# A fused edge-filter, window-attention and mixture-of-experts kernel: attention scores in blocks of 64 rows by 128 columns, sums gathered by transfers

## The chip, the cores and the metric

The kernel runs on one NeuronCore of a Trainium2 chip. The metric is the time of the whole program on the device, in microseconds, as a median of runs. The engines are named as in the profile: PE is TensorE (PEld its weight loads), DVE is VectorE, ACT is ScalarE, POOL is GpSimd, SP is SyncE, which here only issues DMA transfers.

## The reference

For each of 16 images of 256 x 256 pixels a 384 x 256 token matrix is made: 256 rows of edge strength and 128 rows of given text. One transformer layer follows, with 16 heads of 16 channels, a causal window of 64 tokens and ALiBi slopes, and then a router over 8 experts (two per token) beside one shared expert.

```python
gray = einsum('bchw,c->bhw', x, (0.2989, 0.587, 0.114))
edge = abs(conv2d(gray, scharr)).sum(axis=filters) / 2            # two filters
h = concatenate([edge, txt], axis=1)                              # 16 x 384 x 256
n1 = layernorm(h)
q, k, v = split(n1 @ qkv_w.T + qkv_b)                             # 16 heads of 16
s = q @ k.T * HEAD_DIM ** -0.5 + slope[head] * (m - n)            # row n, column m
s = where((m <= n) & (n - m < 64), s, -inf)
h = h + (softmax(s) @ v) @ proj_w.T + proj_b
n2 = layernorm(h)
h = h + sum over the 2 chosen of 8 experts(n2) * score + shared_expert(n2)
```

## The kernel before, in words

The program has two stages. The first goes over the 16 images and ends with each token's row sent to a list of its experts; the second runs the experts over tiles of 256 such rows and then adds up the outputs. Only the first is touched. Every engine has its own program, written out by hand in order; they meet only at semaphores (`wait_ge`), so an instruction that waits holds up all that stands behind it on its engine. `images` (L282) runs `body(i, ...)` of each engine for i = 0 to 15. Each `body` mixes four images: attention of image i, the front of image i+1 (edges, norm1, projections), the grey image of i+2, and the rest of image i-1 and i-2 (output projection, norm2, routing).

Attention of one image goes in four quarters q = 0 to 3 (`QUADS`), with four heads in each; a head's 16 channels lie in one 32-row strip g of the partitions, and the parity of q says which half of the strip (a multiplication by `parity` zeroes the other half). Values are split in a high and a low 16-bit part to keep accuracy. A quarter runs through these steps:

- `smax` (PE, L516): for each head the mask and slopes `mask_a` are laid in a PSUM bank through a product with the identity, and high query times high key is added.
- `row_max` (DVE, L1162): maxima of each row, for two heads at a time. The result `mx` lies beside constants for the slopes.
- `max_turn` (PE, L536) transposes `mx`, and `augment` (DVE, L1174) writes `aug_r`: the low part of the queries, and in the free half of each strip the negated maxima and positions. This write is the mark by which the prediction measures a quarter.
- `masks_and_first`, `scores` (PE, L559, L570): scores again, now transposed (columns on partitions), in a first step with high keys, a second with low keys, a third with `k_a` and `aug_r`, in which slopes and maxima enter. Blocks are 128 columns by 192 rows. Two steps of three heads stand ahead of the wait for `aug_r`.
- `softmax_exp` (ACT, L896): four exponentials of 512 columns, each released by its own head's scores.
- `attend` (PE, L585): the exponentials times the values into bank 4 and times ones (`ones_v`) into bank 5, so that each row's sum lies beside its values. After two quarters `row_sums` (ACT, L903) makes 1/sum as exp(-ln), `normalise` (DVE, L1181) multiplies, `ao_high` (ACT, L911) and `ao_low` (POOL, L1542) split the result for the output projection.

Other steps that matter. POOL's body (L1588) has, in this order: `k_aug(i, 1)`; for i < 8 half of a split of expert weights; `ao_low(i-1, 1)`; the other half and the fetch of the next weights (`weights_in`, up to i = 6); `to_gray(i+2)`; `plus_bias(i+1)`; `gray_low(i+2)`; `scatter(i-2)`; `ao_low(i, 0)`; `shared_bias(i-1)`; `k_aug(i+1, 0)`. ACT's body (L937) has `gray_high(i+2)` (L816), which waits for `to_gray`, behind exp(1) and `root`, and ahead of `norm1_rows(i+1)` and exp(2). PE transposes the norm1 rows (`front_x`) ahead of the turn of quarter 2. DVE's body (L1297) has the routing of images i-1 and i-2 between the quarters. SP's body (L383) loads text and pixels, stores the grey image and reads it back in strips, and stores the outputs of image i-1.

## Time and profile before

| | us |
|---|---|
| median of 3 runs (1275.73 to 1276.5) | 1276.49 |
| profiled execution | 1278.93 |
| its span | 1277.2 |
| PE busy | 1098.8 (86%) |
| DVE busy | 878.3 (69%) |
| ACT busy | 699.4 (55%) |
| POOL busy | 592.6 (46%) |

The span is the time from the first to the last instruction of the profiled execution. Busy times count an engine's instructions, overlapped ones once. Images are worked on until about 700 us, the experts run from about 750 us on, and between lies a short stretch of bookkeeping. In views of time a row gives start, duration, engine, line, operation, what it writes and reads, and in brackets how long its engine had been idle and for whom; "x4" joins instructions of one kind that follow each other.

### The profile page before, as it was taken

To read this page: it belongs to the slowest core of one execution; us is meant where nothing else is said; L and a number is where in the kernel's file an instruction comes from. 1 tells how busy PE (TensorE), PEld (TensorE's weight loads), DVE (VectorE), ACT (ScalarE), POOL (GpSimd) and SP (SyncE) were. 2 spreads that over 40 slices of the span, in tenths; PEclk is the share of its full clock that TensorE was granted. 3 is DMA by queue.
4 is the path that set the end of the run, shared out by engine and by line. 5 is a ranking of instruction groups with operands and counts; after the bars stand their busy time and mean duration, and the time that the engine had idled before them with its cause. 6 is when DMAs were issued, how large, how long until landed. Compare 5 with 4: busy or idle time off the path is not lost.

```text
span 1277.2 us, 39399 instructions
## 1 busy us (share of the span) xinstructions
PE 1098.8 (86%) x13738; PEld 828.3 (65%) x13739; DVE 878.3 (69%) x2263; ACT 699.4 (55%) x1601; POOL 592.6 (46%) x636
## 2 busy tenths in 40 slices
PE   2758988788889999999999239999999999999997
PEld 1435655555556666666666228999999999866665
DVE  4535778877888788887787526666666666657776
ACT  2434565556456666666664116666666666544443
POOL 5556577767856565555543311111111111167765
PEclk9969999999999999999999659999999999999999
DMA  8542354345323332233310242222222222347665
GB/s 233 126 116 61 107 143 113 106 124 148 97 83 117 116 93 78 78 103 116 92 52 27 83 148 76 84 82 82 82 82 82 82 82 82 109 152 218 209 209 166
DMA packets 115564, 141.75 MB, mean 111 GB/s; under 512 B 11210, under 2 KB 94962, under 8 KB 115442
## 3 DMA queue, kind: packets, MB, share of 16 engines
q1 hardware_dynamic: 90226, 85.59, 21.8%
q0 software_dynamic: 25216, 54.46, 15.8%
q8 instruction: 85, 1.39, 0.5%
q14 instruction: 37, 0.30, 0.1%
HBM read 92.41 MB, written 52.47 MB: 113 GB/s over the span
## 4 chain that ended last, share of the span: by engine, by line
PE 56%; ACT 12%; DVE 12%; POOL 10%; issue 6%; DMA 3%; SPq 1%; ACTq 0%; DVEq 0%; POOLq 0%
PE ps L260 14%; PE ps L262 14%; PE ps L261 14%; ACT prob L901 4%; PE ps L555 3%; PE ps L546 3%; PE ps L595 3%; ACT xn L856 2%; DVE mx L1171 2%; PE ps L737 2%; POOL stage L1568 2%; POOL w_h L1569 2%; ACT k_a L893 1%; DVE x L1199 1%; PE ps L496 1%
## 5 line engine op out<-in xcount | busy, mean ns | idle before, releaser
L901 ACT ACTIVATE prob<-ps 128x512 f32<-128x512 f32 x256 | 131.9, 601 | 127.6 <-PE ps L555 127.6
L260 PE MATMUL ps<-xe_h,w_h 128*128 128x256 f16 (+1 forms) x672 | 184.6, 275 | 1.3 <-DVE xe_l L1421 1.3
L997 ACT ACTIVATE u<-ps,bias 128x256 f32<-128x256 f32 (+3 forms) x216 | 106.9, 495 | 143.0 <-PE ps L262 142.1
L262 PE MATMUL ps<-xe_h,w_l 128*128 128x256 f16 (+1 forms) x672 | 184.2, 274 | 0.0
L261 PE MATMUL ps<-xe_l,w_h 128*128 128x256 f16 (+1 forms) x672 | 184.2, 274 | 0.0
L1416 DVE TENSOR_TENSOR hT_l<-hs,hT_h 128x256 f16<-128x256 f32 (+3 forms) x216 | 98.0, 454 | 122.3 <-ACT hs L1006 119.2
L1507 POOL TENSOR_TENSOR one_p<-zero 128x1 f32<-128x1 f32 x103 | 21.9, 213 | 344.7 <-DVE yo L1428 306.5
L1409 DVE SCALAR_TENSOR_TENSOR prd<-ps,bias,u 128x256 f32<-128x256 f32 (+3 forms) x216 | 110.3, 510 | 41.8 <-ACT u L997 27.6
L260 PE MATMUL ps<-w_h,hT_h 128*128 (+3 forms) x480 | 131.3, 274 | 8.2 <-DVE hT_l L1416 7.8
L262 PE MATMUL ps<-w_h,hT_l 128*128 (+3 forms) x480 | 130.7, 272 | 0.0
L261 PE MATMUL ps<-w_l,hT_h 128*128 (+3 forms) x480 | 130.5, 272 | 0.0
L1171 DVE TENSOR_REDUCE mx<-ps 128x4 f16<-128x768 f32 x128 | 122.1, 954 | 0.0
L1651 POOL DMA_INDIRECT yg<-ys_scratch,idxc x96 | 100.2, 1044 | 31.5 <-issue 31.3
L1005 ACT ACTIVATE hT_h<-prd 128x256 f16<-128x256 f32 (+3 forms) x216 | 94.2, 436 | 36.2 <-DVE prd L1409 36.2
L1557 POOL DMA_INDIRECT xs_scratch<-xn,idx x96 | 94.6, 986 | 26.9 <-issue 25.4
L546 PE MATMUL ps<-mask_t,ident_h 128*128 128x512 f16 x256 | 92.3, 402 | 4.7 <-DVE mx L1171 4.7
L595 PE MATMUL ps<-prob,v_pad 128*32 128x192 f32 (+1 forms) x1536 | 92.8, 313 | 1.3 <-ACT prob L901 1.3
L1006 ACT ACTIVATE hs<-prd 128x256 f32<-128x256 f32 (+3 forms) x216 | 91.8, 425 | 0.0
L595 PE MATMUL ps<-prob,ones_v 128*32 128x192 f32 (+1 forms) x1536 | 91.2, 309 | 0.0
L1526 POOL TENSOR_TENSOR k_a<-k_a,aug_k 128x768 f16<-128x768 f16 x32 | 52.4, 1638 | 76.4 <-ACT k_a L893 76.3
L1179 DVE TENSOR_TENSOR aug_r<-q_l,ps 128x384 f16<-128x384 f16 x64 | 35.5, 554 | 73.5 <-PE ps L540 73.5
L1545 POOL TENSOR_TENSOR aoT_l<-aof,aoT_h 128x384 f16<-128x384 f32 x32 | 29.1, 911 | 117.0 <-ACT aoT_h L914 117.0
(217 smaller groups left out, 3095.4 us busy)
## 6 DMA issues: line engine op xcount, KB each, us to landing
xg<-xs_scratch SPq DMA_DIRECT2D x56, 256.0 KB, 3.0
ys_scratch<-yo POOLq DMA_DIRECT2D x56, 256.0 KB, 2.9
strip<-gray_scratch SPq DMA_DIRECT2D x96, 144.0 KB
xin<-in_x_dram SPq DMA_DIRECT2D x32, 384.0 KB, 4.7
h_scratch<-h SPq DMA_DIRECT2D x16, 384.0 KB, 2.4
x_scratch<-x SPq DMA_DIRECT2D x16, 384.0 KB, 3.3
x2c<-x_scratch SPq DMA_DIRECT2D x16, 384.0 KB, 3.5
h1c<-h_scratch SPq DMA_DIRECT2D x16, 384.0 KB, 3.3
```

Source lines behind the costliest of these rows:

```text
L260: nc.tensor.matmul(out_ap, lh, rh, start=start, stop=False)
L261: nc.tensor.matmul(out_ap, lh, rl, start=False, stop=False)
L262: return nc.tensor.matmul(out_ap, ll, rh, start=False, stop=stop)
L546: nc.tensor.matmul(ps[:, g, :], ident_h[:, :], mask_t[:, :], start=True, stop=False, skip_group_check=True)
L595: last = nc.tensor.matmul(ps[32 * g:32 * g + 32, bank, j * P:j * P + w], lhs, prob[:, q % 2, g, j * SPAN:j * SPAN + w], start=q % 2 == 0 a ...
L901: nc.scalar.activation(prob[:, q % 2, g, :], ps[:, g, :], ACT.Exp).then_inc(s["exp"], 1)
L997: nc.scalar.activation(u3[0:m, o, 0:width], ps[0:m, 2 * o, 0:width], ACT.Identity, bias=bias).then_inc(s[nm + "u3"], 1)
L1171: nc.vector.tensor_reduce(out[:, 1:T], ps[:, g:g + 2, P:P + 2 * SPAN].rearrange("p g (t w) -> p t g w", t=2), AX, ALU.max).then_inc(s["mx" ...
L1409: nc.vector.scalar_tensor_tensor(prd[0:m, o, 0:width], ps[0:m, 2 * o + 1, 0:width], bias, u3[0:m, o, 0:width], ALU.add, ALU.mult).then_inc ...
L1416: nc.vector.tensor_tensor(hT_l[0:m, par, c, 0:width], hs[0:m, o, 0:width], hT_h[0:m, par, c, 0:width], ALU.subtract).then_inc(s[nm + "hl"], 1)
L1557: nc.gpsimd.indirect_dma_start(out=xs_d, out_offset=bass.IndirectOffsetOnAxis(ap=idx[:, t, k:k + 1], axis=0), in_=xn2[:, par, t, :], in_of ...
L1651: nc.gpsimd.indirect_dma_start(out=yg[:, par, t, k, :], out_offset=None, in_=ys_d, in_offset=bass.IndirectOffsetOnAxis(ap=idxc[:, par, t, ...
```

## The change

Score blocks are now 64 columns (half a tile, `HALF`) by 128 rows, two of them stacked on the partitions, so that a head takes 384 instead of 512 columns of a bank; masks, exponentials and row maxima shrink with it. `max_turn`'s result goes to the 128 columns that come free. All three score steps stand behind the wait for `aug_r`, and one semaphore count per quarter releases the exponentials. `v_pad` holds ones where it held zeros, so one product gives values in one half of a strip and sums in the other; the two blocks of a row go to banks 4 and 5, `low_part` (ACT) copies the one and `total` (DVE) adds the other. Sums and values then lie in each other's halves, and `swap` (SP) brings them beside each other with 16 SBUF-to-SBUF transfers for each two quarters. `row_sums`, `normalise` and `ao_high` stand later in their programs. The low queries are made once for both parities from PSUM (`q_low`, two calls for each image instead of four), the scale sits in the weights, and the edges' absolute values are taken in the sum on DVE instead of ACT.

```diff
+            def swap(n, ch):                                   # SP
+                sp.wait_ge(s["sum"], 4 * n + 2 * ch + 2)
+                need(sp, s["lnd"], 2 * n + ch)
+                need(sp, s["aof"], 2 * n + ch)
+                for g in range(G):
+                    lo, hi = slice(32 * g, 32 * g + HD), slice(32 * g + HD, 32 * g + 2 * HD)
+                    for dst, src in ((den[lo, :], sums[hi, 0, :]), (den[hi, :], sums[lo, 1, :]),
+                                     (num[lo, :], sums[lo, 0, :]), (num[hi, :], sums[hi, 1, :])):
+                        sp.dma_start(dst, src).then_inc(s["swap"], 16)
             def body(i, par, back1, back2, last):              # SP
                 ...
                     load_x(i + 2)
+                if back1:
+                    swap(i - 1, 1)
                 if after_next(i):
                     gray_out(i + 2)
+                swap(i, 0)
+                if after_next(i):
                     strips(i + 2)
                 ...
             def smax(n, q):                                    # PE
+                for at, g in enumerate(ORDER):
+                    need(pe, s["exp"], 16 * n + 4 * q - 3 + at)
+                    (masks of head g: 128 and 256 columns)
+                for t in range(T):
+                    for f in range(2):
+                        n0 = t * P + HALF * f
+                        lo = max(0, n0 - WINDOW)
+                        for g in ORDER:
+                            (64 rows n0.. x up to 128 columns lo.., into partitions HALF * f)
+                last.then_inc(s["smax"], 1)
+            def masks_and_turn(n, q):
+                pe.wait_ge(s["mx"], 8 * n + 2 * q + 1)
+                masks((2, 3))
+                pe.wait_ge(s["mx"], 8 * n + 2 * q + 2)
+                masks((0, 1))
+                (turn of mx into columns N:512 of banks 0 to 2)
             def scores(n, q):
+                pe.wait_ge(s["aug"], 4 * n + q + 1)
+                pe.wait_ge(s["k_au"], 2 * n + c + 1)
+                for step in range(3):
+                    for j in range(T):
+                        for f in range(2):
+                            m0 = j * P + HALF * f
+                            w = min(P, N - m0)
+                            for g in ORDER:
+                                (64 columns m0.. x w rows, into partitions HALF * f)
+                last.then_inc(s["st"], 1)
             def attend(n, q):
+                need(pe, s["sum"], 4 * n + q)
                 pe.wait_ge(s["exp"], 16 * n + 4 * q + G)
+                (for j, f, g: v_pad[HALF * f:.., j, head] x prob[HALF * f:.., g], bank 4 + f)
             def low_part(n, q):                                # ACT
+                act.wait_ge(s["av"], 4 * n + q + 1)
+                need(act, s["swap"], 256 * (2 * n + q // 2))
+                nc.scalar.copy(sums[:, q % 2, :], ps[:, 4, 0:N]).then_inc(s["low"], 1)
             def row_sums(n, ch):
-                act.wait_ge(s["av"], 4 * n + 2 * ch + 2)
+                act.wait_ge(s["swap"], 256 * (2 * n + ch + 1))
             def body(i, par, back1, back2, last):              # ACT
                 ...
                 if back1:
+                    low_part(i - 1, 3)
+                softmax_exp(i, 0)
+                low_part(i, 0)
+                if back1:
                     row_sums(i - 1, 1)
-                softmax_exp(i, 0)
                 if back1:
                     ao_high(i - 1, 1)
-                if not last:
-                    edge_abs(i + 1, 0)
-                    edge_abs(i + 1, 1)
                 softmax_exp(i, 1)
                 ...                                            # root, gray_high(i + 2), norm1_rows(i + 1)
-                row_sums(i, 0)
+                low_part(i, 1)
                 ...                                            # xt_high, softmax_exp(i, 2), norm2_rows, q_high
-                ao_high(i, 0)
+                row_sums(i, 0)
                 if not last:
                     k_mask(i + 1, 0)
+                low_part(i, 2)
                 if back1:
                     x2_high(i - 1)
                 softmax_exp(i, 3)
+                ao_high(i, 0)
                 if back1:
                     gate_exp(i - 1)
             def total(n, q):                                   # DVE
+                dve.wait_ge(s["low"], 4 * n + q + 1)
+                nc.vector.tensor_tensor(sums[:, q % 2, HALF:N], ps[:, 5, HALF:N], sums[:, q % 2, HALF:N], ALU.add).then_inc(s["sum"], 1)
             def body(i, par, back1, back2, last):              # DVE, without the steps that stay
                 k_low(i, 1)
+                q_low(i, 1)
                 row_max(i, 0)
+                total(i - 1, 3)
                 augment(i, 0)
-                normalise(i - 1, 1)
-                q_low(i, 0, 1)
                 row_max(i, 1)
+                total(i, 0)
                 augment(i, 1)
+                normalise(i - 1, 1)
-                q_low(i, 1, 0)
                 row_max(i, 2)
+                total(i, 1)
                 augment(i, 2)
-                normalise(i, 0)
-                q_low(i, 1, 1)
                 k_low(i + 1, 0)
+                q_low(i + 1, 0)
                 row_max(i, 3)
+                total(i, 2)
                 augment(i, 3)
+                normalise(i, 0)
-                q_low(i + 1, 0, 0)
             # POOL
-            nc.gpsimd.memset(v_pad[:, :, :, :], 0.0).then_inc(s["vz"], 1)
+            nc.gpsimd.memset(v_pad[:, :, :, :], 1.0).then_inc(s["vz"], 1)
```

Lines in round brackets without code stand for the products that they describe.

## Rows read from the trace of the kernel before

**Rows 1.** Busy times of two stretches, one early and one late image.
```profile
core 0: us, PE busy (x) PEld busy (x) DVE busy (x) ACT busy (x) POOL busy (x), PEclk, DMA share, GB/s
271.00:315.00 44.00, 35.57 (x587) 24.17 (x585) 32.70 (x88) 23.86 (x49) 31.51 (x31) 0.96 0.43 112
475.00:513.00 38.00, 35.21 (x598) 23.87 (x598) 31.23 (x89) 24.54 (x51) 22.14 (x20) 1.00 0.32 98
```
**Rows 2.** DVE in time: first marks of images 1, 7, 8 and 14.
```profile
101.75 0.56 DVE L1179 TENSOR_TENSOR aug_r<-q_l,ps 128x384 f16<-128x384 f16 x1 [1.34 <-PE ps L540]
...
365.87 0.56 DVE L1179 TENSOR_TENSOR aug_r<-q_l,ps 128x384 f16<-128x384 f16 x1 [0.98 <-PE ps L540]
...
405.19 0.55 DVE L1179 TENSOR_TENSOR aug_r<-q_l,ps 128x384 f16<-128x384 f16 x1 [0.98 <-PE ps L540]
...
636.71 0.55 DVE L1179 TENSOR_TENSOR aug_r<-q_l,ps 128x384 f16<-128x384 f16 x1 [0.98 <-PE ps L540]
```
**Rows 3.** Image 8 in time: ACT, POOL and the marks of quarters 1 and 2.
```profile
409.18 0.53 ACT L914 CAST aoT_h<-aof 128x384 f16<-128x384 f32 x1
409.79 0.91 POOL L1545 TENSOR_TENSOR aoT_l<-aof,aoT_h 128x384 f16<-128x384 f32 x1 [5.25 <-ACT aoT_h L914]
...
415.18 0.56 DVE L1179 TENSOR_TENSOR aug_r<-q_l,ps 128x384 f16<-128x384 f16 x1 [0.44 <-PE ps L540]
...
415.69 1.51 POOL L1521 TENSOR_TENSOR xin<-xin 128x512 f32<-128x512 f32 x1
...
418.97 0.60 ACT L819 CAST gray_hl<-xin 128x512 f16<-128x512 f32 x1
420.21 1.58 ACT L856 ACTIVATE xn<-h,nmr,nwt 128x256 f32<-128x256 f32 x3 [0.63 <-DVE nmr L1131]
...
423.92 0.55 DVE L1179 TENSOR_TENSOR aug_r<-q_l,ps 128x384 f16<-128x384 f16 x1 [0.44 <-PE ps L540]
```
**Rows 4.** Image 5 in time: POOL's split and ACT's grey copy.
```profile
281.40 0.91 POOL L1545 TENSOR_TENSOR aoT_l<-aof,aoT_h 128x384 f16<-128x384 f32 x1 [2.29 <-ACT aoT_h L914]
...
297.46 0.62 ACT L819 CAST gray_hl<-xin 128x512 f16<-128x512 f32 x1 [5.76 <-POOL xin L1521]
```
**Rows 5.** ACT in time, quarters 2 to 3 of image 8.
```profile
425.32 2.06 ACT L901 ACTIVATE prob<-ps 128x512 f32<-128x512 f32 x4 [1.37 <-PE ps L555]
...
429.03 1.58 ACT L856 ACTIVATE xn<-h,nmr,nwt 128x256 f32<-128x256 f32 x3 [0.76 <-DVE nmr L1131]
...
433.56 0.78 ACT L919 CAST x<-ps 128x768 f16<-128x768 f32 x1
```
**Rows 6.** DVE in time: routing scores, low parts and row maxima of image 8.
```profile
399.41 0.17 DVE L1228 TENSOR_REDUCE rsum<-rex 128x3 f32<-128x24 f32 x1
...
401.19 0.62 DVE L1159 SCALAR_TENSOR_TENSOR k_l<-ps,bq,k_h 128x384 f16<-128x384 f32 x1
...
409.75 1.36 DVE L1153 SCALAR_TENSOR_TENSOR q_l<-qs,parity,q_h 128x384 f16<-128x384 f32 x1
...
412.26 0.42 DVE L1170 TENSOR_REDUCE mx<-ps 128x2 f16<-128x256 f32 x1
...
413.79 0.95 DVE L1171 TENSOR_REDUCE mx<-ps 128x4 f16<-128x768 f32 x1
```
**Rows 7.** PE in time, quarter 0 and masks of quarter 1, image 8.
```profile
406.83 0.33 PE L555 MATMUL ps<-aug_r,k_a 32*128 32x192 f16 x3
...
407.06 0.38 PE L555 MATMUL ps<-q_h,k_l 32*128 32x192 f16 x3
...
413.61 0.61 PE L546 MATMUL ps<-mask_t,ident_h 128*128 128x512 f16 x2 [0.37 <-DVE mx L1171]
```
**Rows 8.** Groups of the whole run: busy us, mean ns, idle before.
```profile
L595 PE MATMUL ps<-prob,ones_v 128*32 128x192 f32 (+1 forms) x1536 | 91.2, 309 | 0.0
```
**Rows 9.** SP's queue in time, and one issue group with us to landing.
```profile
7.49 0.27 SPq L358 DMA_DIRECT2D prob<-in_L_ffn_b_dram  x1
...
390.33 2.77 SPq L340 DMA_DIRECT2D strip<-gray_scratch  x6
...
h_scratch<-h SPq DMA_DIRECT2D x4, 384.0 KB, 2.4
```

## Prediction of the time after the change

> **What bounds the kernel now.** I read the busy table by stretches first. In 38 us of a late image TensorE is busy 35.2 us and in 44 us of an early one 35.6 us [rows 1]: the same work, so the 6 us that the early image is longer are a wait, and GpSimd (POOL) is the engine whose busy time differs, 31.5 against 22.1 us. Then I took one mark per quarter of an image, the write of `aug_r` on VectorE (DVE), and measured from mark to mark. One image takes (365.87 - 101.75) / 6 = 44.0 us for images 1 to 6, 39.3 us for image 7, and (636.71 - 405.19) / 6 = 38.6 us for images 8 to 13 [rows 2]. The four quarters are a ring through all engines: row maxima on DVE, turn on PE, `aug_r` on DVE, scores on PE, exponentials on ScalarE (ACT), the next row maxima. TensorE's 90% is work laid into the waits of that ring, with transposes and projections that themselves wait for ACT and POOL. So what counts is the ring's length, and which in-order queue joins it.
>
> One joining is visible. ACT's `gray_high` (L819) stands in front of the norm1 rows, and these in front of the transposes that PE does ahead of quarter 2's turn. In a late image `ao_low` starts on POOL at 409.79, the grey image is ready at 417.20, and ACT comes for it at 418.97: 1.8 us spare [rows 3]. In an early image POOL splits and fetches weights between the two; `ao_low` at 281.40, `gray_high` at 297.46, and ACT has stood idle 5.76 us for it [rows 4]. That idle time is the early images' extra length.
>
> **The change, part by part.** I take A for the end of a mark and walk each quarter to the next A.
>
> Scores. All 72 score products now come after `aug_r`; before, two of the three steps ran beside it for three heads. In the old code twelve score products start between 406.83 and 407.06, and in the same 0.23 us the fourth head's strip takes its 512 columns alone [rows 7]. So a strip needs 0.23 us per 512 columns, and 12 products in it cost 19 ns each. A step now has 704 columns per strip in 64-row blocks: if the two halves of a strip run one after the other, 3 x 704 / 512 x 0.23 = 0.95 us; if they overlap, half of that; by the count, 72 x 19 ns = 1.4 us. I take 0.95 us and 0.25 for drain and start, 1.2 us from A to the first exponential, bounds 0.7 (the halves overlap) to 1.65 (by the count).
> The Trainium skill (TensorE: Matmul & The Clock Gate, "Wait — 56ns, not 53.3ns?") says that start-to-start never falls below about 25 ns however few columns a product has. By that rule the three steps cost 72 x 25 ns = 1.8 us, not 0.95. The twelve starts in 0.23 us speak against it for products in different strips; no row shows 64-column tiles.
>
> Exponentials. Four of 512 columns take 2.06 us [rows 5]; at 384 columns 1.55 by proportion, 2.06 if width costs nothing. I take 1.7.
> Row maxima: 2.48 us from 412.26 to 414.74, of which the long ones 0.86 each at their spacing [rows 6]; the short ones go, so 1.8. From the last maximum to `aug_r` it took 0.44 [rows 3, 6]; now the masks of the second pair stand before the turn, 0.43 us for two at 512 columns [rows 7], 0.32 at 384: 0.75 in all.
> Products with ones, smaller masks, lower attend: TensorE work that goes. The ones products alone are 91.2 us busy over the run [rows 8]. I price them at nothing, since the ring and not PE sets the length; the faster rival below is their price.
> Low queries: two DVE passes instead of four, but both stand now in front of row maxima (quarters 0 and 3).
> `low_part` on ACT: 0.5 us each (a 384-column copy took 0.53 [rows 3]); `total` on DVE: 0.35 (256 columns took 0.42 [rows 6]). `total` waits for `low_part` and stands in front of `augment`.
>
> Transfers. 16 of 24 KB for each half image on SP's queue. A short one took 0.27 us to issue, strips 0.46 (six in 2.77), and a 384 KB store lands 2.4 us after issue [rows 9]. With a little between two I take 16 x 0.31 + 2.4 = 7.4 us from sum to landed, nearer the short one, which they resemble in size; the bounds are 16 x 0.27 + 2.4 = 6.7 and 16 x 0.46 + 3 = 10.4. Queued behind them on SP are the grey store and the strips, which the next image needs much later.
>
> Quarter 0 to 1. DVE went 6.5 us from mark to next row maxima (405.74 to 412.26), a low-query pass of 1.36 in it [rows 2, 6]. That pass goes: 5.15. Then 1.8 + 0.75 + 0.55 = 8.3 us; it was 10.0.
>
> Quarter 1 to 2, the step that decides. `normalise` of the image before is now behind quarter 1's `augment`, because its denominators come by transfer (sum at A - 0.9 of the quarter before, landed 7.4 later, two passes of 0.5: just ready). So `ao_high` is no longer behind exp(0) but ends 0.6 + 0.5 after quarter 1's mark, and `ao_low` on POOL starts at A + 1.2 (`ao_high` to `ao_low` was 0.61 start to start). In image 8 it started 4.05 us after quarter 0's mark; now 8.3 + 1.2 = 9.5 after it. POOL's order is untouched: everything behind `ao_low` moves by 5.4 us, against 1.8 spare. Late image: grey ready 7.41 later at A + 8.6, `gray_high` 0.55, norm1 rows 1.6: A + 10.75. From their end (421.79) to the next mark's end (424.47) it took 2.7 [rows 3]. Sum 13.4 us; it was 8.7. Early image: 16.06 instead of 7.41 [rows 4]: 22.1 us. No cover is left: `low_part(1)`, `total(1)`, the transposes and exp(2) all stand behind `gray_high`.
>
> Quarter 2 to 3. Scores 1.2, exp 1.7, then 1.65 from exp's end (427.38) to the norm2 rows, and 4.53 from these to `x2_high` [rows 5]. `ao_high` leaves that chain (-0.4), `row_sums` (+1.0) and `low_part` (+0.5) join it ahead of `total(2)`, 0.35, and `aug_r`, 0.55; `x2_high` follows. Sum 1.2 + 1.7 + 1.65 + 4.53 - 0.4 + 1.0 + 0.5 + 0.35 + 0.55 = 11.1; it was 8.7. The denominators' transfers start at about A - 0.7 and are in by A + 6.7, before ACT asks at A + 8.7.
>
> Quarter 3 to the next image. 1.2 + 1.7, `ao_high` 0.5, the small exponential 0.25, routing scores 1.8 (399.41 to 401.19) [rows 6], `k_low` and `q_low` 0.6 each, then 1.8 + 0.75 + 0.55: 9.75.
>
> A late image: 8.3 + 13.4 + 11.1 + 9.75 = 42.55, six of them +24 us. An early one 51.25, six of them +43.5. Image 7 has a weight split but no fetch, about +5.5. The last half image has nothing to hide its transfers: `low_part`, `total` and 7.4 us, +8. That is +81. The longer PE waits also lower its clock: the early stretch with its 5.8 us wait shows a granted clock of 0.96, the late one 1.00 [rows 1], that is, part of the time at 1.2 and not 2.4 GHz. The transposes, masks and scores behind the wait are on the ring; about 0.7 us for 13 images, +9. In all +90. The profiled execution took 1278.9 us (span 1277.2), 2.4 above the median of the runs, so 1369 there and **1367 us** as a median. The expert stage is untouched.
>
> **The rivals.**
> Faster: PE is the bound, the ring shortens with its work. For it: 35 of 38 us busy. Price: the 91.2 us of ones products gone, 1277 - 91 = about 1186. Against it: quarter 1 to 2 then waits for POOL, and no PE work shortens POOL's 7.41 us. The change is faster only from the point where the other three quarters, 29.1 us by the sum above, come under 25 us in late images and under 22 in early ones; the steps that stand in a row there are longer than that by the rows. 6%.
> Absorbed: quarters 0 and 3 shorten more than I allow (exp 1.55, overlapped scores, no idle DVE), some 4 us an image: 1367 - 14 x 4 = 1311. 10%.
> Slow transfers: 10.4 us each. Then `row_sums` is ready 2.2 us late for quarter 1 and 1 us late for quarter 3, +3.2 x 14: 1412. For it the strips' 0.46, against it the short one's 0.27. 12%.
> Start-bound scores, so that stacking two blocks buys nothing: 72 products at 19 ns are 1.4 us, +0.45 in quarters 2 and 3 of 15 images (quarter 0 is set by DVE, quarter 1 by POOL): 1380. For it: twice the products of before. Against it: the 19 ns may themselves be the strip's columns. 10%.
> At the 25 ns of the Trainium skill's page named above the same rival would come to +0.9 a quarter, 1394.
> Forecast as worked out: 60%, own range 1335 to 1390. The last 2% are no change.
>
> **How the numbers follow.** The range runs from the absorbed to the slow-transfer case, 1312 to 1412; outside lie the faster case and half of each end. A difference under 0.2% (2.5 us) can't be told from none here. Faster 0.06, same 0.02, slower 0.92.
>
> **What would show it.** ACT's wait at `gray_high` for POOL in every image from 1 to 13, about 4 us late and 13 us early (now six times, 30 us in total); `ao_low` some 9.5 us after quarter 0's mark; quarter 1 to 2 at 13 and 22 us; a granted clock below 1.00 in late images; SP issuing 16 transfers in 5 us; the stage before the expert tiles 90 us longer and the expert stage the same. It is wrong if `gray_high` finds its input ready in late images, or if score products take over 2 us a quarter, or if ACT waits for the transfers.

## The result, and the profile after

The changed kernel takes 1544.35 us (1543.0 to 1547.1) against 1276.49: ratio 1.210, 95% interval 1.208 to 1.212. The profiled execution took 1545.4 us. The direction was forecast, the size was not: 1367 forecast, range 1312 to 1412.

The page first: span and busy times, the granted clock in 40 slices, and the chain that ended last, by engine.

```profile
span 1543.7 us, 46056 instructions
...
PE 1071.4 (69%) x16810; PEld 812.6 (53%) x16811; DVE 874.3 (57%) x2163; ACT 682.6 (44%) x1633; POOL 583.7 (38%) x636
...
PEclk9777777777777777778788876569999999999999
...
PE 32%; SPq 22%; POOL 14%; DVE 10%; issue 9%; ACT 7%; DMA 6%; DVEq 0%; ACTq 0%; POOLq 0%
```

SP's queue is 22% of the chain that sets the end; it was 1% in the kernel before. Next the busy table by stretches: an early image, a late image, and the expert stage. The first two answer to [rows 1].

```profile
core 0: us, PE busy (x) PEld busy (x) DVE busy (x) ACT busy (x) POOL busy (x), PEclk, DMA share, GB/s
352.00:415.00 63.00, 35.25 (x785) 23.70 (x783) 32.77 (x85) 23.44 (x52) 31.29 (x32) 0.76 0.38 99
642.00:697.00 55.00, 34.93 (x789) 24.07 (x787) 32.56 (x83) 23.43 (x52) 21.26 (x19) 0.78 0.28 82
1010.00:1543.00 533.00, 503.94 (x4256) 429.32 (x4256) 334.15 (x760) 301.56 (x777) 154.66 (x224) 0.98 0.39 120
```

From the first expert product to the end it is 519 us in both kernels, so all of the loss lies ahead of that: the last mark comes 252 us later, and from there to the first expert product it takes 72 us instead of 58. An image has the same 35 us of TensorE time in it as before, now spread over 55 to 63 us instead of 38 to 44. Work went, but at a granted clock of 0.76 to 0.78 (1.00 is 2.4 GHz, 0.50 is 1.2) what is left takes longer: a 384-column projection product (`xT_h`, `qkvT_h`) took 0.33 us in most cases before and now takes 0.33 or 0.53, in the mean 0.44 where it was 0.35. No engine became busier; everything waits more. What ACT waits for, from 100 to 980 us (total, times, longest):

```profile
ACT prob L894 <- PE ps L582: 152.5, 55, 8.5
ACT sums L900 <- DMA num<-sums: 129.7, 15, 10.1
ACT gray_hl L819 <- POOL xin L1526: 107.6, 13, 13.3
ACT rd L906 <- DMA num<-sums: 58.2, 16, 13.7
```

The first row is the ring itself, exponentials that wait for scores (162.7 us over the whole run, 127.6 before). The third row is the wait that was forecast, in 13 images. The second and fourth are waits for the small transfers, and the second was in no sum of the prediction. Image 10 in time, all engines:

```profile
641.88 1.15 SPq L393 DMA_DIRECT2D den<-sums  x2
642.22 0.61 DVE L1177 SCALAR_TENSOR_TENSOR aug_r<-q_l,parity,ps 128x384 f16<-128x384 f16 x1 [0.37 <-PE ps L565]
642.89 0.36 PE L582 MATMUL ps<-q_h,k_h 32*64 32x128 f16 x24
643.07 0.42 PE L582 MATMUL ps<-q_h,k_l 32*64 32x128 f16 x24
643.30 0.40 PE L582 MATMUL ps<-aug_r,k_a 32*64 32x128 f16 x24
643.79 1.64 ACT L894 ACTIVATE prob<-ps 128x384 f32<-128x384 f32 x4 [4.76 <-PE ps L582]
...
652.27 1.22 SPq L393 DMA_DIRECT2D num<-sums  x2
654.84 0.48 ACT L900 COPY sums<-ps 128x384 f32<-128x384 f32 x1 [9.41 <-DMA num<-sums]
655.76 0.60 DVE L1177 SCALAR_TENSOR_TENSOR aug_r<-q_l,parity,ps 128x384 f16<-128x384 f16 x1
...
664.21 0.62 ACT L819 CAST gray_hl<-xin 128x512 f16<-128x512 f32 x1 [4.49 <-POOL xin L1526]
...
667.07 1.82 SPq L332 DMA_DIRECT2D gray_scratch<-gray_hl  x2
669.00 1.14 SPq L393 DMA_DIRECT2D den<-sums  x2
669.62 0.61 DVE L1177 SCALAR_TENSOR_TENSOR aug_r<-q_l,parity,ps 128x384 f16<-128x384 f16 x1 [2.41 <-PE ps L565]
...
678.93 1.22 SPq L393 DMA_DIRECT2D num<-sums  x2
681.45 0.52 ACT L906 ACTIVATE rd<-den 128x384 f32<-128x384 f32 x1 [2.92 <-DMA num<-sums]
684.34 0.60 DVE L1177 SCALAR_TENSOR_TENSOR aug_r<-q_l,parity,ps 128x384 f16<-128x384 f16 x1
...
686.25 1.64 ACT L894 ACTIVATE prob<-ps 128x384 f32<-128x384 f32 x4 [1.66 <-PE ps L582]
...
688.86 0.45 DVE L1234 TENSOR_TENSOR score<-rex,rinv 128x24 f32<-128x24 f32 x1
689.23 1.80 POOL L1544 TENSOR_TENSOR h<-h,sb2b 128x768 f32<-128x768 f32 x1
689.34 1.74 DVE L1235 TENSOR_TENSOR biased<-score,gb 128x24 f32<-128x24 f32 x1
691.00 1.63 POOL L1531 TENSOR_TENSOR k_a<-k_a,aug_k 128x768 f16<-128x768 f16 x1
691.12 1.61 DVE L1241 TENSOR_TENSOR cmp<-biased 128x64 f32<-128x64 f32 x1
...
697.08 0.62 DVE L1177 SCALAR_TENSOR_TENSOR aug_r<-q_l,parity,ps 128x384 f16<-128x384 f16 x1 [0.37 <-PE ps L565]
```

Three things are to be seen. Sixteen transfers take from 641.88 to 653.49 to issue, and their first reader starts 1.3 us later. That reader is not `row_sums` but `low_part(0)` (L900), because the sums' buffer is still being read. The second set stands on SP behind the grey store (667.07), which holds it for 1.8 us after `total` has ended (667.20), and `row_sums` (L906) waits for it. And where DVE's routing products meet GpSimd's long additions (L1544, L1531), a product of 0.18 us takes 1.74.

The clock can be read from the same image. One microsecond from the mark's end of quarter 0 and of quarter 3:

```profile
642.83:643.83 1.00, 0.82 (x73) 0.70 (x72) 0.96 (x4) 0.04 (x1) 0.00 (x0) 1.00 0.17 42
684.94:685.94 1.00, 0.95 (x72) 0.94 (x72) 1.00 (x2) 0.00 (x0) 0.00 (x0) 0.50 0.85 190
```

The 72 scores of quarter 0, with products on TensorE up to them, start within 0.6 us at 2.4 GHz; those of quarter 3, after 4.21 us in which TensorE stood idle, within 0.9 us at 1.2 GHz. From the mark's end to the first exponential it is 0.9 to 1.1 us in quarter 0 of images 1 to 13 and 1.3 us in quarter 3 of all of them.

The quarters, from `aug_r` to `aug_r` as in [rows 2], means over images 1 to 6 (early) and 8 to 13 (late), in us; the rows below the second are the experiments of the next section:

```
                          early: q0-1 q1-2 q2-3 q3-0  image | late: q0-1 q1-2 q2-3 q3-0  image
before                           10.6 13.5  9.6 10.3   44.0 |       10.0  8.8  8.8 11.0   38.6
forecast                          8.3 22.1 11.1  9.75  51.25|        8.3 13.4 11.1  9.75  42.55
after                            12.8 21.6 14.0 13.3   61.8 |       13.0 12.6 15.3 13.7   54.7
two transfers                     8.2 21.6 11.1 14.0   54.9 |        9.2 13.5 11.4 14.2   48.4
grey image first                 12.9 11.0 17.1 13.5   54.5 |       12.7 10.2 17.0 13.5   53.4
both                             10.1 10.2 12.8 14.0   47.0 |        9.9  8.6 11.0 14.3   43.8
second buffer for the sums        8.4 26.0 14.0 13.4   61.7 |        8.5 16.3 15.7 13.5   54.0
bias ahead of ao_low             13.2 21.7 14.0 10.9   59.8 |       13.3 12.9 14.9 10.9   51.9
all three                        10.6 10.7 12.3 12.6   46.3 |       10.0  9.1 10.9 10.9   40.9
```

### The profile page after: what moved, and what is told of

Same layout as the page of the kernel before. It is cut to its first block, busy times and chain, and to the rows that moved or that the text cites. A ratio compares the mean times of both kernels' runs of the same rounds, so it can differ in the third digit from the quotient of the medians.

```text
span 1543.7 us, 46056 instructions
## 1 busy us (share of the span) xinstructions
PE 1071.4 (69%) x16810; PEld 812.6 (53%) x16811; DVE 874.3 (57%) x2163; ACT 682.6 (44%) x1633; POOL 583.7 (38%) x636
## 3 DMA queue, kind: packets, MB, share of 16 engines
q0 software_dynamic: 25216, 54.46, 13.1%
## 4 chain that ended last, share of the span: by engine, by line
PE 32%; SPq 22%; POOL 14%; DVE 10%; issue 9%; ACT 7%; DMA 6%; DVEq 0%; ACTq 0%; POOLq 0%
SPq L393 20%; PE ps L261 10%; PE ps L263 9%; PE ps L262 9%; DMA num<-sums 4%; DVE mx L1169 2%; DVE biased L1235 2%; PE ps L737 2%; POOL hp L1538 2%; POOL stage L1573 1%; POOL w_h L1574 1%; POOL xin L1522 1%; POOL xin L1521 1%; PE ps L582 1%; ACT prob L894 1%
## 5 line engine op out<-in xcount | busy, mean ns | idle before, releaser
L894 ACT ACTIVATE prob<-ps 128x384 f32<-128x384 f32 x256 | 104.8, 496 | 166.7 <-PE ps L582 162.7
L1183 DVE TENSOR_TENSOR sums<-ps,sums 128x320 f32<-128x320 f32 x64 | 31.3, 489 | 220.0 <-ACT sums L900 220.0
L582 PE MATMUL ps<-q_h,k_h 32*64 32x128 f16 (+1 forms) x1536 | 28.0, 255 | 157.1 <-DVE aug_r L1177 156.2
L513 PE MATMUL ps<-ident,xn 128*128 128x128 f32 x192 | 36.2, 340 | 137.2 <-ACT xn L850 102.8
L1169 DVE TENSOR_REDUCE mx<-ps 128x6 f16<-128x768 f32 x128 | 116.7, 957 | 12.1 <-PE ps L548 11.9
L582 PEld LDWEIGHTS ps<-q_h,k_h 32*64 32x64 f16 x1536 | 16.3, 123 | 171.7 <-DVE aug_r L1177 171.7
L513 PEld LDWEIGHTS ps<-ident,xn 128*128 128x128 f32 x192 | 27.0, 174 | 143.1 <-issue 123.3
L900 ACT COPY sums<-ps 128x384 f32<-128x384 f32 x64 | 29.6, 462 | 141.4 <-DMA num<-sums 129.7
```

Source lines behind the costliest of these rows:

```text
L894: nc.scalar.activation(prob[:, q % 2, g, :], ps[:, g, 0:N], ACT.Exp).then_inc(s["exp"], 1)
L1169: nc.vector.tensor_reduce(mx[:, pr].rearrange("p t (g r) -> p g t r", g=G)[:, g:g + 2, :, col], ps[:, g:g + 2, 0:N].rearrange("p g (t w) - ...
```

## The experiments

All ratios are against the kernel before, with its 95% interval.

**Two transfers.** The changed kernel with
```
-    for g in range(G): ...      # 16 transfers of 16 partitions
+    for dst, src in ((den[:, :], const[:, :]), (num[:, :], sums[:, 0, :])):
+        sp.dma_start(dst, src).then_inc(s["swap"], 16)
```


> The changed kernel with two full-height transfers per half image in place of sixteen of 16 rows; the sums are left unaligned and the denominators are a constant, so attention is not computed. Theory: the transfers were priced too low. In image 10 of the changed kernel they issue every 0.62 us and are in 13 us after the first, and two waits of ACT inherit that: low_part(0) (idle 9.41 us) and row_sums (idle 2.92 us). Without them aug_r of quarter 1 comes when the row maxima, masks and turn are done, some 4.4 us earlier, and quarter 2 to 3 shortens by 2.9; 14 x 7.3 and 10 in the last image: 1544 - 112 = 1432 us. Rival, the half clock: the waits only stand over TensorE work at 1.2 GHz that is late by itself; then the marks move by less than 2 us an image and the time stays above 1510.


1417.53 us, ratio 1.111 (1.107 to 1.115): 127 us less. Quarter 0 to 1 comes to 8.2 and quarter 2 to 3 to 11.1 us in early images (9.2 and 11.4 in late ones), where the forecast had 8.3 and 11.1. ACT waits for these transfers once, 5.3 us in the last image. The expert stage, which now routes by wrong values, is as long as before (518 us from its first product). The price of the transfers was the mis-sized term.

**Is it bytes or transfers?** The same sixteen, half the columns (12 KB):
```
-    (den[lo, :], sums[hi, 0, :]), ...
+    (den[lo, 0:N // 2], sums[hi, 0, 0:N // 2]), ...
```


> The changed kernel with the sixteen transfers cut to half the columns, 12 KB each; the other half of the columns is left out (constant denominators). Theory: issue is paid by the transfer, not by the byte: still 0.62 us each, and the time stays within 20 us of 1544. Rival: the 0.62 us are the bytes of 16 rows; then 0.31 us each and some 1440 us.


1554.16 us in a single run. SP's queue, first and last pair of a set:

```profile
649.83 1.15 SPq L393 DMA_DIRECT2D den<-sums  x2
...
659.72 1.22 SPq L393 DMA_DIRECT2D num<-sums  x2
```

Again 0.59 us is the median of one issue, as at 24 KB, and this set takes 11.1 us. With half the bytes nothing is saved: the issue is paid by the transfer.

**Only the first of the two waits.** A second buffer for the sums, so that `low_part(0)` waits for nothing of the image before:
```
-    need(act, s["swap"], 256 * (2 * n + q // 2))
+    need(act, s["swap"], 256 * (2 * n + q // 2 - 1))     # sums[:, q // 2, ...]
```


> The changed kernel with a second buffer for the sums, so that low_part(0) no longer waits for the last transfers of the image before. Theory: the two waits on one set of transfers stand one behind the other on ACT. The mark of quarter 1 comes 4.4 us earlier, but row_sums, which stands behind low_part(0) and ahead of the exponentials of quarter 1, waits for the same landing, so quarter 1 to 2 grows by the same 4.4 us: 1544 within 8 us. Rival: the early mark is a gain, since TensorE and DVE go on with the edge sum and the statistics: 14 x 4.4, 1482 us.


1541.62 us, ratio 1.207 (1.204 to 1.209): no gain of use. ACT in time:

```profile
649.43 0.48 ACT L900 COPY sums<-ps 128x384 f32<-128x384 f32 x1 [4.42 <-PE ps L595]
654.16 0.52 ACT L906 ACTIVATE rd<-den 128x384 f32<-128x384 f32 x1 [4.26 <-DMA num<-sums]
```

`low_part` runs 5 us earlier and the next instruction that needs the same transfers takes the wait over; quarter 0 to 1 falls by 4.5 us, quarter 1 to 2 grows by 3.7 to 4.4. A trace that puts 130 us on one wait does not promise 130 us for removing it.

**GpSimd's order at quarter 1.** The changed kernel, grey image ahead of the weight splits and `ao_low`, the weight fetch behind `gray_low`:
```
     k_aug(i, 1)
+    to_gray(i + 2)
     weights_split(...); ao_low(i - 1, 1); weights_split(...)
-    weights_in(e + 1); to_gray(i + 2)
     plus_bias(...); gray_low(i + 2)
+    weights_in(e + 1)
```


> The changed kernel with GpSimd's order alone altered: grey image ahead of the weight splits and ao_low, weight fetch behind gray_low. Theory: quarter 1 to 2 is as predicted the wait of gray_high for GpSimd behind ao_low (13.3 us idle in image 5, 4.5 in image 10). Without it the norm rows wait for the statistics on DVE: quarter 1 to 2 falls by 3 us in late and 11 in early images, to 11.5 in both: 1544 - 6 x 11 - 7 - 6 x 3 = 1453 us. Rival: the transfers are the only real limit, the half image's 16 transfers take what quarter 1 to 2 gives; then quarter 2 to 3 grows by what quarter 1 to 2 loses and the time stays above 1500.


1480.8 us, ratio 1.161 (1.158 to 1.164): 64 us, not 91. Quarter 1 to 2 did what was expected, 21.6 to 11.0 in early images. But quarter 2 to 3 grew from 14 to 17, as the rival had it in part:

```profile
609.30 1.37 SPq L332 DMA_DIRECT2D gray_scratch<-gray_hl  x2
610.77 1.15 SPq L393 DMA_DIRECT2D den<-sums  x2
...
622.80 0.52 ACT L906 ACTIVATE rd<-den 128x384 f32<-128x384 f32 x1 [5.80 <-DMA num<-sums]
```

The mark of quarter 2 ends at 609.45 here, but the set still stands behind the grey store on SP, and that store waits for GpSimd's `gray_low`, which ends at 609.27. So the set starts 1.3 us after the mark's end, where it started 1.2 us ahead of it in the changed kernel; it still takes 12 us, and `row_sums` stands 5.8 us instead of 2.9. SP's order, grey store ahead of the second set, was left as it is in every run.

**Both together.** Two transfers and the grey image first.


> Both edits together (attention left out as in the first). Theory: two separate delays in different quarters, so the gains add: 1544 - 112 - 91 = 1341 us, all images alike at some 44.5 us. What is then left over the kernel before (65 us) is scores behind aug_r, low_part and total in the ring, the routing scores stretched from 1.8 to 5.0 us beside GpSimd, and the clock. Rival: one delay hides behind the other, so the pair gains less than the larger alone plus half of the smaller: above 1390.


1339.02 us, ratio 1.051 (1.045 to 1.057): 205 us of the 268 are these two. That the time came within 2 us of the 1341 expected is luck in part: the two terms were 127 and 64 us and not 112 and 91, and the pair gains 15 us more than their sum: with two transfers quarter 2 to 3 of late images no longer grows (11.4 to 11.0, where it went from 15.3 to 17.0).

**The collision.** The changed kernel, at the end of an image on GpSimd:
```
+    shared_bias(i - 1)
+    k_aug(i + 1, 0)
     ao_low(i, 0)
-    shared_bias(i - 1)
-    k_aug(i + 1, 0)
```


> The changed kernel with GpSimd's shared_bias and k_aug ahead of ao_low(i,0), so that they run before and not beside the routing scores on DVE. Theory: those take 5.0 us instead of 1.8 because GpSimd runs beside them; alone they are back under 2.5 us. q_low then waits for ACT's q_n and the row maxima for the masks, so an image gains only 1.3 us where quarter 3 to the next took 12.7, up to 4 where it took 14 to 16: 1544 - 25 = 1519 us. Rival: the small operations are long for another reason (the lower clock does not touch DVE, but ACT runs beside them too): they stay at 5 us and the time at 1544.


1507.94 us, ratio 1.180 (1.178 to 1.182): 36 us from the order of three instructions on an engine that is busy 21 of 55 us in a late image.

```profile
668.34 0.91 POOL L1550 TENSOR_TENSOR aoT_l<-aof,aoT_h 128x384 f16<-128x384 f32 x1 [3.12 <-ACT aoT_h L913]
...
669.32 0.18 DVE L1235 TENSOR_TENSOR biased<-score,gb 128x24 f32<-128x24 f32 x1
...
669.54 0.23 DVE L1241 TENSOR_TENSOR cmp<-biased 128x64 f32<-128x64 f32 x1
```

The same two products take 0.18 and 0.23 us instead of 1.74 and 1.61, the routing scores 2.06 us instead of 5.0, and quarter 3 to the next image comes to 10.9 us (forecast 9.75).

**All three.**


> Two transfers, grey image first, and shared_bias and k_aug ahead of ao_low(i,0), all three in the changed kernel (attention left out as before). Theory: with the waits gone, quarter 3 to the next still took 12.3 to 15.8 us, set by the routing scores beside GpSimd; it falls to 11: 1339 - 14 x 2.7 = 1301 us. Rival: it is the 12 value products, which now wait for q_low and stand ahead of the turn, at half clock; then it falls by less than 1 us and the time stays above 1325.


1306.62 us, ratio 1.022 (1.019 to 1.025). A late image is 40.9 us, 2.3 above before: quarter 2 to 3 at 10.9 against 8.8, which the forecast had at 11.1 (`low_part`, `row_sums` and `total` in the ring).

**One part alone.** Low queries once, on the kernel before:
```
-    q_low(n, c, pr): q_l[:, pr, c] = qs[:, c] * parity - q_h[:, pr, c]        # 4 an image
+    q_low(n, c):     q_l[:, c] = (ps[:, FB + 1] + bq4) - q_n[:, c]            # 2 an image
-    pe.wait_ge(s["q_ev"], ...)
+    pe.wait_ge(s["q_lo"], ...)
```
As in the change, the scale goes into the weights and `augment` multiplies by `parity`.


> One part of the change alone on the kernel before: low queries made once per channel half from the scores' bank, two passes an image in place of four, TensorE's waits on q_lo. Theory: it gives 1.3 us in quarter 0 to 1, and takes 2 us in quarter 2 to 3, where q_low stands ahead of the row maxima and waits for ACT's q_n behind the norm2 rows (1.64 us idle in the changed kernel), the transposes behind it: 1276 + 14 x 0.7 = 1286 us. Rival: two DVE passes less are a gain everywhere, 1276 - 20 = 1256 us.


1285.91 us, ratio 1.007 (1.004 to 1.010). Quarter 2 to 3 is 10.7 in late images against 8.8: the pass stands ahead of the row maxima and waits there for ACT (1.64 us). Half as many passes, and slower. But the number was met by other terms than expected: quarter 0 to 1 gave 0.3 us in late images and not 1.3, and quarter 3 to the next, which the sum left out, fell from 11.0 to 9.5. So late images stay as they were (38.7 against 38.6 us), and the loss is in the early ones (45.2 against 44.0).

**What the clock is worth.** The changed kernel with products that nobody reads, in TensorE's two long waits; then the same with the collision out:
```
+    for _ in range((0, 36, 0, 30)[q]):
+        nc.tensor.matmul(ps[:, 3, N:512], ident_h[:, :], mask_t[:, :], start=False, ...)
     pe.wait_ge(s["aug"], 4 * n + q + 1)
```


> The changed kernel with products into columns that nobody reads, in the two places where TensorE waits longest for aug_r: 36 of 128 columns in quarter 1, 30 in quarter 3, some 2 to 4 us in waits of 5.0 and 4.2 us. Theory: the clock is a small term; the granted clock of the image stage rises from 0.75 to 0.85 or more, and the products behind the two waits start no earlier, so 0.5 to 1 us an image: 1544 - 10 = 1534 us. Rival: the clock is much of the loss, since everything that TensorE does on the ring runs at 1.2 GHz; then 3 us an image or more, under 1500.


1566.12 us, ratio 1.223 (1.220 to 1.227), 22 us slower where 10 faster was expected: in images 3 to 5 ACT's masked keys came a little earlier, GpSimd's additions and the weight split followed each other without a gap, and five of DVE's routing products in a row took 1.6 to 1.8 us each; quarter 3 to the next image took 18.2 to 18.5 us. From the first mark of image 1 to the last mark the granted clock rose from 0.76 to 0.80, not to 0.85.


> The changed kernel with shared_bias and k_aug ahead of ao_low(i,0) (1508 us), and the same 66 products an image in TensorE's two long waits. Theory: with the collision out of the way quarter 3 to the next stays at 11 us, and the clock, a small term, gives 0.5 to 1 us an image: 1508 - 10 = 1498 us. Rival: the clock carries much of the loss; under 1480. If it is above 1508 again, the products themselves cost more than the clock gives.


1511.91 us, ratio 1.184 (1.182 to 1.187), against 1507.94 without the products. A late image of the kernel without them and of the one with them:

```profile
568.00:622.00 54.00, 34.78 (x806) 24.68 (x804) 31.62 (x87) 24.21 (x54) 22.78 (x20) 0.81 0.29 84
```

```profile
564.00:618.00 54.00, 41.00 (x871) 29.80 (x870) 31.71 (x87) 24.04 (x54) 22.86 (x20) 0.81 0.30 85
```

TensorE is 6 us busier and the granted clock is 0.81 in both. So the products did not do what they were for in this image. Over all images they did in part: from the first mark of image 1 to the last mark the clock is 0.82 against 0.77, and in quarter 3 the scores start at a full clock in 7 of images 1 to 13, where without the products it was one. There the first exponential follows the mark's end by 0.9 to 1.2 us instead of 1.3. Early images fall from 59.8 to 59.0 us, late ones rise from 51.9 to 53.3. What a full clock would bring beyond some 0.4 us for a quarter's scores stays open.

**The kernel before, with its own wait removed.** [rows 4] shows ACT idle 5.76 us for the grey image in early images. First with the order of the fourth experiment:


> The kernel before with the same GpSimd order. Theory: its early images were longer only by gray_high's wait of 5.8 us, so images 1 to 6 fall from 44.0 to 38.6 us: 1276 - 32 = 1244 us. Rival: the input image is not in yet when GpSimd comes for it earlier, or the splits now run beside DVE's small operations and stretch them; then 1270 or more.


1296.62 us, ratio 1.016 (1.012 to 1.019): slower. In early images quarter 1 to 2 did fall, from 13.5 to 8.8, but quarter 3 to the next rose from 10.3 to 15.3. Quarter 0 to 1 rose too, by 2.5 us in early and late images: the grey image now runs beside the routing choice on DVE, where a pass of 24 columns (`chosen`, image 10) takes 1.22 us instead of 0.18. Image 4 in time:

```profile
258.66 6.47 DVE L1230 TENSOR_TENSOR score<-rex,rinv 128x24 f32<-128x24 f32 x1
259.18 0.93 POOL L1545 TENSOR_TENSOR aoT_l<-aof,aoT_h 128x384 f16<-128x384 f32 x1
260.06 1.84 POOL L1539 TENSOR_TENSOR h<-h,sb2b 128x768 f32<-128x768 f32 x1
261.85 3.22 POOL L1526 TENSOR_TENSOR k_a<-k_a,aug_k 128x768 f16<-128x768 f16 x2
```

A product of 24 columns, 0.18 us in all 16 images of the kernel before, ends when the last of four operations on GpSimd does.

Then the grey image only ahead of the second split and the fetch, directly behind `ao_low`:


> The kernel before with one move on GpSimd: the grey image directly behind ao_low, ahead of the second weight split and the weight fetch; all that follows keeps its time. After the last round: to put it ahead of everything shortened quarter 1 to 2 from 13 to 8.7 us in every early image, but one 24-element product on DVE took 6.47 us instead of 0.18 while GpSimd ran beside it, and the time rose to 1297. Theory: with the work beside the same DVE instructions as in late images, early images fall from 44.0 to 39: 1276 - 30 = 1246 us. Rival: GpSimd has too much work in early images wherever it stands, the wait moves to another instruction; 1270 or more.


1267.34 us, ratio 0.992 (0.991 to 0.993): 10 of the 30 us expected. Quarter 1 to 2 is 9.1, but in images 2 to 5 GpSimd is late at the end and meets DVE's low-query pass:

```profile
207.75 3.93 DVE L1153 SCALAR_TENSOR_TENSOR q_l<-qs,parity,q_h 128x384 f16<-128x384 f32 x1
...
207.84 1.82 POOL L1539 TENSOR_TENSOR h<-h,sb2b 128x768 f32<-128x768 f32 x1
209.61 1.65 POOL L1526 TENSOR_TENSOR k_a<-k_a,aug_k 128x768 f16<-128x768 f16 x1
```

With the scatter as the last work of an image, so that the three operations come ahead of the routing scores:
```
     gray_low(i + 2)
-    scatter(i - 2, par)
-    ao_low(i, 0); shared_bias(i - 1); k_aug(i + 1, 0)
+    shared_bias(i - 1); ao_low(i, 0); k_aug(i + 1, 0)
+    scatter(i - 2, par)
```


> The kernel before with the grey image behind ao_low, and now the scatter as GpSimd's last work of an image, behind shared_bias, ao_low(i,0) and k_aug. In the last round with the grey image alone quarter 1 to 2 fell from 13 to 9 us, but quarter 3 to the next rose from 10.4 to 17.8 in images 2 to 5: ao_low, shared_bias and k_aug, pushed against the routing scores, made a 384-column pass on DVE 3.93 us long. Theory: these three are what collides, the scatter's descriptors are not; with the order turned, early images come to 40 us: 1276 - 25 = 1251 us. Rival: GpSimd is simply full in early images; the scatter pushes the weight split and the next ao_low, and the time stays at the 1267 of the last round.


1247.72 us, ratio 0.976 (0.974 to 0.977), as expected; quarter 3 to the next is 10.5 in early images. Quarter 0 to 1 rose to 13.0 in images 3 to 7, where the weight split now runs beside the routing choice on DVE.

Then the low-query pass of quarter 1 ahead of quarter 0's row maxima:


> The same, and the low-query pass of quarter 1 moved ahead of quarter 0's row maxima, where DVE stands idle 1.22 us in a late image. Theory: quarter 0 to 1 is 10.0 us against 8.7 in the others because this pass stands in DVE's full row ahead of the row maxima (0.6 to 1.36 us); so 14 x 1.2 less: 1251 - 17 = 1234 us. Rival: the row maxima wait for TensorE anyway, and the pass delays quarter 0's: no gain, or 5 us slower.


1241.35 us, ratio 0.971 (0.969 to 0.972). Quarter 0 to 1 of late images fell by 0.3 us and not 1.2: DVE now waits there for ACT's edge values. Quarter 3 to the next, which no term had, gave 0.5 us more (11.0 to 10.5).

So with one part of the change, the edge sum on DVE, on top:


> The fastest version so far (grey image behind ao_low, scatter last, low-query pass ahead of the row maxima) with one part of the change: the edge sum in one absolute-value reduction on DVE from the bank, no passes on ACT. Theory: in late images DVE waits 0.6 us for ACT's absolute values ahead of the row maxima of quarter 1; that goes, the reduction is 0.69 against 0.42 to 0.68 us: 0.5 us in 8 images, 1241 - 4 = 1237 us. Rival: DVE is the bound of that quarter and the longer reductions make it 2 to 4 us slower.


1239.62 us, ratio 0.971 (0.969 to 0.972), the fastest run here; against the version before it (0.9709 and 0.9708) the gain can't be told from none over the whole run, though late images go from 37.6 to 37.3 us.

Last, the first half of the split behind the grey image:


> The fastest version (1240 us) with the first half of the weight split moved behind the grey image on GpSimd, so that it no longer runs beside the routing choice on DVE (a 192-element product takes 2.45 us there instead of 0.35). Theory: quarter 0 to 1 of images 3 to 7 falls from 13.1 to 9.1 us as in late images: 1240 - 5 x 4 = 1220 us. Rival: the split then runs beside the norm1 statistics of quarter 1 and stretches those; quarter 1 to 2 grows by as much, 1240 us.


1244.76 us, ratio 0.975 (0.973 to 0.977), the rival: quarter 0 to 1 of images 3 to 7 falls to 9.1, quarter 1 to 2 rises from 8.7 to between 11.9 and 12.6, and small operations on DVE are stretched again:

```profile
265.19 3.00 POOL L1567 TENSOR_TENSOR w_l<-stage,w_h 128x704 f16<-128x704 f32 x2
...
266.77 1.45 DVE L1275 CAST idx<-slot_f 128x6 uint32<-128x6 f32 x1
268.13 1.59 DVE L1143 SCALAR_TENSOR_TENSOR q_l<-qs,parity,q_h 128x384 f16<-128x384 f32 x1
...
268.15 1.17 POOL L1570 TENSOR_TENSOR w_l<-stage,w_h 128x512 f16<-128x512 f32 x1
```

Three things were not tried. The scores' first two steps were not put back ahead of `aug_r` in the changed kernel; the turned maxima now lie in the same banks as the scores of three heads, and `aug_r` reads them there. The ones product was not kept with blocks of 64 rows. And no run has the new blocks alone on the kernel before, so what they gain by themselves is not shown.

## Why the prediction was right in direction and wrong in size

- **Quarter 1 to 2** was forecast at 13.4 and 22.1 us and measured at 12.6 and 21.6, for the reason given: `ao_low` behind quarter 1's `normalise` (it starts 1.15 us after the mark's end, 1.2 forecast), the grey image behind it, ACT idle for it in 13 images. The fourth experiment takes it away and the quarter falls to 10.2 and 11.0.
- **Scores** were right where the clock was full: three steps start at 642.89, 643.07 and 643.30, and the first exponential comes 0.96 us after `aug_r` (1.2 forecast). A step is 24 products in 0.18 to 0.23 us; by the prediction's own price its 704 columns one after the other would be 0.32. So the halves of a strip overlap, at least in part, and the start-bound rival falls. With it falls, for products in different strips and halves, the floor of about 25 ns a product that the Trainium skill gives (TensorE: Matmul & The Clock Gate, "Wait — 56ns, not 53.3ns?"): here it is 8 to 10 ns. In quarter 2 the first exponential came 2.0 us after the mark's end in the mean of images 1 to 13, above the bound of 1.65; why is not shown.
- **Transfers**: the term of 16 x 0.31 + 2.4 = 7.4 us was the first that failed. Measured are 11.6 us of issue and 1.3 to the first reader, 13 us, above the upper bound of 10.4. The bound was taken from strips at 0.46 us; no transfer between two places in SBUF stood in the trace before, and the two that the price was laid between, from DRAM, were no bracket for it.
- **The wait that was not counted** is in the step on quarter 0 to 1. The prediction has `low_part` as 0.5 us of work and asks only whether the denominators are in for `row_sums` and `normalise`. But `low_part(0)` waits for the same set, because it writes the buffer that the set reads, and it stands ahead of `total` and so of `aug_r`. With the second buffer, where it does not wait, it begins 4.8 to 8.2 us after the mark of quarter 0, 6.2 in most images. A set of 7.4 us, begun 0.3 us ahead of the mark, would have cost it some 1 us; in the changed kernel it began 11.0 to 13.2 us after the mark, and quarter 0 to 1 was 13.0 and not 8.3. Without the sixteen transfers it is 8.2 to 9.2.
- **Quarter 2 to 3**: that the set would be in by A + 6.7, before ACT asks at A + 8.7, failed by the same price: `row_sums` began at A + 9.7 to A + 13.1 in images 1 to 13. The prediction also had the grey store behind the transfers. SP's program has it ahead of the second set, and in images 0 to 13 that set starts within 0.5 us of the end of the store's issue. Without the sixteen transfers the quarter is 11.1 to 11.4, as summed, though not term by term: the first exponential comes 1.5 us after the mark's end there and not 1.2.
- **Quarter 3 to the next image** kept the routing scores at 1.8 us [rows 6]. They take 5.0. `ao_low(i,0)` moved behind quarter 3's mark, GpSimd's two additions moved with it, and they now lie beside the scores. The prediction counted what stands in row on one engine, and priced GpSimd's move at nothing. That cost 36 us.
- **The sum**: of the 177 us missing, 127 are the transfers and 36 the collision, each taken away alone. Some 14 are left. Quarter 3 to the next image is still 1.1 us above its sum without the collision, and 14 times that is about as much, but no run takes it away.
- **The clock** had 9 us in the sum. The gains above hold what the clock gave back (0.76 to 0.82 between the marks with two transfers), so its part of the loss is not shown by a run. Rows show one piece: scores at 1.2 GHz bring the first exponential 0.4 us later than at 2.4 (1.3 against 0.9 us with two transfers too), and they ran at 1.2 in quarter 3 of all images from 1 to 13 and in quarter 1 of most. In quarter 3 ACT stood idle for them, so about 0.4 us an image, an estimate from these rows.
- **The rivals**: slow transfers was the right one of the four, with 45 us where 127 were due, since it had the price too low still, and `row_sums` alone waiting. The prediction's own sign of being wrong, ACT waiting for the transfers, came true.

## What to carry to other kernels

A transfer's price is its count times its issue: take it from a transfer of the same kind, and if the trace has none, from a measurement. When a buffer is handed to a queue, look for every instruction that writes it again, not only for the one that wants the result. Ask also what stands ahead of a transfer on its queue. And an order on GpSimd was not free here while DVE had small SBUF products to do: the order of three operations cost one kernel 36 us, and with the grey image's place it gave the other 2.4%.

## What the hardware showed that was not expected

- Sixteen-partition transfers inside SBUF take 0.59 us each to issue on SP (median), at 24 KB as at 12 KB. A set of sixteen takes 10.0 to 12.8 us, 11.3 in the mean, since single issues take up to 2 us. The two of 128 partitions and 192 KB that took their place in the first experiment take 0.47 and 0.60 us (medians).
- DVE's operations on SBUF are stretched beside GpSimd: a product of 0.18 us becomes 1.74 or 6.47 us, a low-query pass of 0.6 becomes 3.93, a cast of 0.17 becomes 1.45, while GpSimd's addition keeps its 1.8 us. Row maxima, and low parts that read a PSUM bank, keep their length (1.82 and 0.62 us in the changed kernel). The Trainium skill has the rule (SBUF — State Buffer, "SBUF: two separate sides"): the two engines share a pair of ports as a lock that one of them holds for a whole instruction, DVE when it reads two SBUF operands or runs in a two-port mode. The traces agree for the products and the low-query pass, which read two SBUF operands; in which mode the cast ran no trace shows. And they go past one instruction: in the first order tried on the kernel before, one product stood through four of GpSimd's in a row.
- A gap closed on GpSimd can cost more than it saves: with its operations at the end of an image back to back, an image of 60 to 63 us took 66 to 69.
